# Routed experts: where VectorE makes the next expert's low weight halves within an expert's last block

## The diff under test

Of the eight subtractions in a split block, the first two (`j` = 0 and 1, both of `w1l`) stand at the block's head, before GL of column 0, together with the two waits on the loaded weights, which belong to `j` = 0. The other six follow the GL of columns 0 to 5, where before the eight followed columns 0 to 7. The first seven experts' last blocks have this; other blocks are as before.

```diff
+            EARLY = 2
+
             def low_w(g, i, j):
...
             def block(b, i, g, split=False):
+                if split:
+                    for j in range(EARLY):
+                        low_w(g + 1, 1 - i, j)
                 for j in range(HT):
                     low_g(dve, b + SBLK, j)
-                    if split:
-                        low_w(g + 1, 1 - i, j)
+                    if split and j + EARLY < HT:
+                        low_w(g + 1, 1 - i, j + EARLY)
 
                     if j == 4:
                         dve.wait_ge(info_read, b + 1)
```

## The computation

```python
shared = new_gelu(xf @ Wfc_s + bfc_s) @ Wproj_s + bproj_s
probs = jax.nn.softmax(xf @ Wr, axis=-1)
topk_p, topk_i = jax.lax.top_k(probs, 2)
topk_p = topk_p / jnp.sum(topk_p, axis=-1, keepdims=True)
gate = gate.at[arange(N)[:, None], topk_i].add(topk_p)      # gate: N x 8, zeros
for e in range(8):
    h = new_gelu(xf @ Wfc[e] + bfc[e]) @ Wproj[e] + bproj[e]   # 256 -> 1024 -> 256
    routed = routed + h * gate[:, e:e + 1]
return shared + routed
```

## Where the time went without the edit

| what | before |
|---|---|
| median of three runs, us | 1060.21 |
| profiled execution's own time, us | 1057.7 |
| its span in the profile, us | 1055.9 |
| PE (TensorE matmul) busy, us | 959.6 (91%) |
| DVE (VectorE) busy, us | 696.8 (66%) |
| ACT (ScalarE) busy, us | 454.5 (43%) |
| GL, 128x256, in 560 to 1050 us: count, mean ns | 304, 424 |
| low weight halves, 128x512: count, mean ns | 28 `w1l` at 681, 28 `w2l` at 684 |

### One profiled run, no edit

The page is one execution under the profiler, slowest core; times in us unless marked ns, Lnnn a source line. Parts: engine busy times, 40 slices in busy tenths (PEclk is TensorE's granted clock), DMA queues, the critical chain, the costliest instruction groups (busy, mean ns, idle before and its releaser), DMA issues.

```text
span 1055.9 us, 21575 instructions
## 1 busy us (share of the span) xinstructions
PE 959.6 (91%) x6873; PEld 890.7 (84%) x6874; DVE 696.8 (66%) x2095; ACT 454.5 (43%) x1139; POOL 376.9 (36%) x468
## 2 busy tenths in 40 slices
PE   6866888999999999999788999999999999999995
PEld 4645768888888888888788899999999999999995
DVE  4557878888788888788765446465645546564643
ACT  2202324434444444344333355555555555555553
POOL 4334426423334323334312143342352424243222
PEclk9878989999999999999998899999999999999998
DMA  9303211001110001100001373745282734664222
GB/s 272 111 11 95 80 41 48 20 26 40 40 40 30 20 30 40 40 30 24 28 34 58 103 211 49 199 91 154 50 208 46 187 57 98 153 135 117 45 40 31
DMA packets 48165, 82.68 MB, mean 78 GB/s; under 512 B 6417, under 2 KB 30884, under 8 KB 48133
## 3 DMA queue, kind: packets, MB, share of 16 engines
q0 software_dynamic: 31056, 57.46, 22.5%
q1 hardware_dynamic: 17076, 24.84, 8.1%
HBM read 55.32 MB, written 26.96 MB: 78 GB/s over the span
## 4 chain that ended last, share of the span: by engine, by line
PE 43%; issue 28%; DVE 13%; POOL 12%; ACT 1%; POOLq 1%; DMA 0%; DVEq 0%; SPq 0%; ACTq 0%
PE ps_nd L675 15%; PE ps_proj L660 9%; POOL out L621 5%; PE ps_ri L660 4%; PE ps_proj L744 3%; DVE rden L1352 3%; PE ps_ip L660 3%; PE ps_nd L847 3%; PE ps_h L823 2%; POOL h L569 2%; POOL v_rows L506 2%; PE ps_t L751 1%; POOL rstd L502 1%; PE ps_h L834 1%; DVE A L1414 1%
## 5 line engine op out<-in xcount | busy, mean ns | idle before, releaser
L1177 DVE TENSOR_TENSOR GL<-g_act,GH 128x256 fp32r<-128x256 f32 (+1 forms) x424 | 185.3, 439 | 190.8 <-ACT GH L1024 168.7
L675 PE MATMUL ps_nd<-w2h,GH 128*128 128x256 f32 x832 | 248.3, 298 | 25.4 <-DVE GL L1177 12.0
L1019 ACT ACTIVATE g_act<-ps_proj,fcb 128x256 f32<-128x256 f32 (+1 forms) x280 | 130.8, 467 | 309.7 <-PE ps_proj L660 303.5
L675 PE MATMUL ps_nd<-w2l,GH 128*128 128x256 f32 x832 | 235.4, 283 | 0.0
L675 PE MATMUL ps_nd<-w2h,GL 128*128 128x256 f32 x832 | 233.9, 281 | 0.0
L675 PEld LDWEIGHTS ps_nd<-w2h,GH 128*128 128x128 f32 x832 | 157.9, 190 | 35.9 <-DVE GL L1177 12.2
L1024 ACT CAST GH<-g_act 128x256 fp32r<-128x256 f32 x416 | 161.4, 397 | 0.0
L675 PEld LDWEIGHTS ps_nd<-w2l,GH 128*128 128x128 f32 x832 | 158.2, 190 | 0.0
L675 PEld LDWEIGHTS ps_nd<-w2h,GL 128*128 128x128 f32 x832 | 157.7, 190 | 0.0
L660 PE MATMUL ps_proj<-xh,w1h 128*128 128x256 f32 x544 | 116.4, 295 | 9.2 <-issue 4.5
L621 POOL DMA_INDIRECT out<-yb,rows_to x72 | 114.0, 1584 | 16.6 <-issue 12.7
(11 more groups left out here) (272 smaller groups left out, 1874.5 us busy)
## 6 DMA issues: line engine op xcount, KB each, us to landing
R<-v_rows SPq DMA_DIRECT2D x37, 260.0 KB
w1h<-fc_w POOLq DMA_DIRECT2D x9, 1024.0 KB
w2h<-pj_w POOLq DMA_DIRECT2D x9, 1024.0 KB
stage<-fc_w POOLq DMA_DIRECT2D x9, 1024.0 KB
stage<-pj_w POOLq DMA_DIRECT2D x9, 1024.0 KB
v_rows<-tail_rows SPq DMA_DIRECT2D x16, 260.0 KB, 4.1
x<-x SPq DMA_DIRECT2D x16, 256.0 KB, 3.5
out<-yb SPq DMA_DIRECT2D x16, 256.0 KB, 2.1
```

The costliest lines, as they stand in the source:

```text
L675: last = pe.matmul(banks[a], g[:, j, a * P:(a + 1) * P], w[i][:, j, :], start=(j == 0 and q == 0), stop=(j == HT - 1 and q == 2))
L1019: act.activation(g_act[:, j % G_SLOTS, 0:width], banks[j % len(banks)][:, 0:width], ACT.Gelu_apprx_tanh, bias=fcb[i][:, j:j + 1]).then_inc ...
L1177: dve.tensor_tensor(GL[:, j, 0:width], g_act[:, j % G_SLOTS, 0:width], GH[:, j, 0:width].bitcast(F32), ALU.subtract).then_inc(gl_done, 1)
```

## Expected

The prediction took TensorE to set the pace in the routed experts, with tail gain about 0 and a head loss of 2 to 3.5 us: 1060.2 + 2.6 = 1062.8 us, likely in 1058.0 to 1068.0.

## Timing with the edit

The kernel needs nearly the same time, 0.45% less.

The changed kernel takes 1054.68 us (median of six runs, 1052.88 to 1056.96) against 1059.95 us for the kernel before, run beside it (six runs, 1057.44 to 1060.82). The ratio is 0.9955, with a 95% interval of 0.9938 to 0.9971: faster by 0.3% to 0.6%. The forecast was 1062.8 us in 1058.0 to 1068.0, so the time lies on the other side and outside the range.

What follows compares the result with a forecast made beforehand.

Steps and rivals of the forecast that it cites:

- TensorE sets the pace and the change can only touch the seams: Routed experts: TensorE's blocks follow one another in about 12 us without gap; only seams, 8.4 us in all, can change.
- the gap at a seam is TensorE's own loop exit, register loads and loop entry: Seven seams: four gaps of 1.0 us and three of 1.5 us are TensorE's own overhead, not shortened by earlier XL.
- an earlier tail of VectorE's work therefore gains about 0: Tail of an expert's last block: XL could end some 0.9 us earlier, yet the gain is about 0.
- two subtractions at the head make TensorE 0.3 to 0.5 us late in each split block: Head of seven split blocks: subtractions start 0.3 to 0.5 us after yb, delaying GL of column 0; loss 2 to 3.5 us.
- slack: Block's head: TensorE takes up GL of column 0 at 691.28, GL done at 691.22, claimed about 0.05 us to spare.
- The rival that the prediction named, that the gap hangs on XL: Seams: XL 0.9 us earlier gives back most of 1.0 us, head almost free; about 1055 us; faster by over 0.3%: 0.16.

## Review

### Why the prediction was wrong

The main cause of the measured gain: in the last block of an expert the change takes away the subtraction that stood on VectorE between the low part GL of column 6 and that of column 7. GL of column 7 is so done 0.6 us earlier against TensorE. TensorE's sequencer waits for that GL before it leaves the loop over the expert's blocks, so the next expert's first matmul starts 2.0 us after that GL (2.5 us at every second seam, a seam being the change from one expert to the next), whatever else is early or late. TensorE's idle time at the seven seams fell from 8.4 to 4.4 us, and the routed stage from 429.37 to 425.03 us, out of 5.3 us between the medians (1059.95 to 1054.68). The stage is that of the profiled executions; the other 0.9 us are not explained, and the 95% interval of the gain alone goes from 3.1 to 6.6 us.

- The step that TensorE sets the pace and the change can only touch the seams was right. Blocks inside an expert take 11.96 to 11.98 us before and after; the seven blocks that hold a seam fell from 13.2 to 13.8 us to 12.6 to 13.2 us.
- The step that the gap at a seam is TensorE's own loop exit, register loads and loop entry, and that XL (the low part of the next tokens) does not set it, was right. TensorE's control instructions fill the time up to 0.06 us before the next expert's first matmul. With GL of column 7 moved ahead of the last two subtractions, and XL still ending 0.2 us after TensorE's last matmul, the gaps were 0.4 and 0.9 us and the kernel took 1056.17 us against 1058.74.
- The step that failed is the next one: that an earlier tail of VectorE's work therefore gains about 0. It looked at the two trailing subtractions only as work ahead of XL, and took the loop overhead as a gap that nothing on VectorE can shorten. But one of the two also stood ahead of GL of column 7, and the overhead is counted from that GL, the last thing that TensorE's instructions wait for in the block. With GL done just as the last six matmuls (0.9 us) are due, 1.0 to 1.5 us of the overhead stand bare behind them; with GL 0.6 us earlier, 0.4 to 0.9 us. So the tail gained 4.0 us over seven seams. One subtraction put back between GL of columns 6 and 7, with all else of the change kept, brought the gaps back to 1.0 and 1.5 us and the time to 1059.24 us.
- The step that two subtractions at the head make TensorE 0.3 to 0.5 us late in each split block, 2 to 3.5 us in all, was wrong too: it was 0. The estimate took part of VectorE's 1.15 us of idle time for its loop exit and the waits on the loaded weights. In the trace the first subtraction starts as the block's result yb ends (688.52 against 687.97 + 0.62 us), the two take 1.22 us to the start of GL, and TensorE starts its first second-product matmul 0.06 us after GL, as before. These 0.06 us, which the prediction read as slack, are none: with the last two subtractions behind GL of column 7, GL of column 0 came 0.5 us late at one seam, and TensorE again started 0.05 us after it. With the head alone changed the kernel took 1058.11 us against 1058.74 (ratio 0.9986, 0.9967 to 1.0005), and its routed stage 429.46 us.
- The rival that the prediction named, that the gap hangs on XL, put the time at about 1055 us, which is what was measured; that was luck, as its cause was wrong: XL late costs nothing in the gaps (above), and with the one subtraction put back XL was 0.4 us early, GL late, and nothing was gained.

The trace of the kernel before held the answer: GL of column 7 was done at 699.50, and TensorE's loop exit began at 699.57. The first of the matmuls that wait for this GL started at 699.63, 0.13 us behind it, where in a block without subtractions GL is ready 0.73 us ahead. The waits view does not show this, since TensorE's matmuls did not stand still there.

Of the 2.0 us, some 0.3 us go by until the branch out of the loop is done, 1.4 us from the first load of a loop bound to the end of the second's handling, and the rest is the entry of the next loop. At the three long seams the outer loop over pairs of experts also jumps back, and its control instructions come on top with 0.5 us. After the change GL of column 7 starts 0.14 us after the end of the GH that it needs (697.27 to 697.41), as in every other block, so a further shift of subtractions has little left to gain there. The six kernels put it at two places only, some 0.13 or 0.73 us ahead of the matmuls that wait for it. Loading the loop bounds before the exit was not tried.

The Trainium skill, in "Perfetto Trace Analysis", section "Sequencer Loop", has a sequencer push engine instructions into a queue, where they wait for their semaphores, and start control instructions itself. The trace agrees in that control instructions run while matmuls are still to come: after the change the loop exit begins at 697.90, and the block's last matmul at 699.15. For the wait on GL of column 7 it does not: by that rule alone the exit need not wait for GL, and here it began 0.06 to 0.07 us after GL's end at 42 seams in six kernels. The measurement decides.

### What to carry to other kernels

Where an engine's idle time at the end of a loop is put down to issue, look for the last wait ahead of the loop's exit: here the overhead ran from there, so that the producer of that last operand was worth speeding up even though the engine never visibly stood still for it. Test this by lining up the start after the gap with each candidate event over several variants, and keep the one whose distance stays the same; then see in the rows of the loop's own lines when its control instructions began. Keep work that nobody waits for soon from between the last operands of a block. Behind them it is not free either: with two subtractions behind GL of column 7 the routed stage took 1.45 us more than with the change, with one behind XL 0.3 us more (one trace of each). Put it into a stretch where its engine is seen to idle; at the block's head two subtractions cost nothing, and just filled the 1.15 us that were idle. A third was not tried.

### What the runs showed of the hardware

- From the end of GL of column 7 to the next expert's first matmul: 1.99 to 2.04 us at the four seams inside a pair of experts and 2.50 to 2.54 us at the three where the outer loop jumps back, in six kernels.
- TensorE's sequencer did not pass the wait for GL of column 7: its next control instruction began 0.06 to 0.07 us after GL's end at all 42 seams. It did run ahead of the matmuls behind that wait, by 0.96 us in the kernel before and 1.53 us in the changed one (from the start of the loop's exit to the end of the block's last matmul).
- The load of a loop bound into a register of TensorE's sequencer took 0.30 to 0.31 us, at all seven seams before and after.
- By the Trainium skill, "Advanced Engine Details and Errata", section "Control Flow Timing", an unconditional branch takes about 51 ns and a compare-and-branch about 108 ns. In the traces before and after, the compare-and-branch of the outer loop took 214 to 216 ns where it jumped back and 83 ns where it did not, and the measurement decides; the 0.5 us that the jump back adds are more than both of these figures together.
- VectorE left its loop over blocks and passed two satisfied waits without a visible gap: the first subtraction started 0.07 us before yb's recorded end (687.97 + 0.62 = 688.59, start 688.52).
- A wait that the profile puts down to the event that came last (XL, with GL of column 7 moved first: seven waits, 4.4 us) was not set by it: with XL 1.0 us earlier against TensorE's last end, in the changed kernel, the seven waits were 4.4 us too.
